# Roots of the norms from GpSimd's power, and a weight split moved from GpSimd to VectorE

**Trace summary.** One profiled execution on the slowest core, in us unless ns is written; L12 is line 12 of the kernel. 1 busy time (PEld: TensorE's weight loads), 2 busy tenths in 40 slices (PEclk: granted clock), 3 DMA queues, 4 the chain that ended last, 5 costly groups with the idle time before them and its releaser, 6 DMA issues.

```text
span 210.5 us, 3931 instructions; the slowest of 8 cores (207.5 to 210.5 us)
## 1 busy us (share of the span) xinstructions
PE 190.5 (91%) x1382; PEld 174.9 (83%) x1382; DVE 151.9 (72%) x319; ACT 128.8 (61%) x310; POOL 82.4 (39%) x78
## 2 busy tenths in 40 slices
PE   7998899998977699999999999959978799999983
PEld 7988799997866599999999999834667798998973
DVE  0627948888757976899986786966497859764783
ACT  2344744832249679972876776762468989855081
POOL 8492090390023500084333307662816467750000
PEclk9999999999999999999999999976999999999999
DMA  5563899915580006989999999999900000000001
GB/s 112 162 218 77 218 237 406 378 76 50 171 230 0 0 3 195 246 263 187 258 207 318 297 290 269 266 220 235 232 23 2 5 0 0 3 0 0 3 0 50
DMA packets 11492, 31.08 MB, mean 148 GB/s; under 512 B 2386, under 2 KB 8082, under 8 KB 8722
## 3 DMA queue, kind: packets, MB, share of 16 engines
q1 hardware_dynamic: 8018, 26.84, 44.4%
q0 software_dynamic: 2560, 3.15, 11.8%
q10 hardware_dynamic: 896, 0.85, 1.5%
HBM read 26.38 MB, written 0.26 MB: 127 GB/s over the span
## 4 chain that ended last, share of the span: by engine, by line
PE 65%; DVE 16%; issue 7%; ACT 6%; DMA 4%; POOL 1%; DVEq 0%; ACTq 0%; POOLq 0%
PE bank L481 26%; PE bank L780 7%; PE bank L594 7%; PE bank L502 6%; PE bank L669 4%; DMA b_sb<-in_b 4%; PE bank L878 3%; ACT ex L389 3%; DVE prob_lo L413 2%; PE bank L378 2%; PE bank L798 2%; PE bank L617 2%; PE bank L563 2%; PE bank L712 2%; DVE eo_s L413 1%
## 5 line engine op out<-in xcount | busy, mean ns | idle before, releaser
L425 POOL TENSOR_TENSOR ex<-ex,row_inv 128x512 f32<-128x512 f32 x20 | 21.3, 1067 | 23.1 <-DVE row_inv L410 23.0
L481 PE MATMUL bank<-slots_sb,ring 128*128 128x128 f32 x256 | 30.0, 275 | 0.0
L481 PEld LDWEIGHTS bank<-slots_sb,ring 128*128 128x128 f32 x256 | 29.3, 192 | 0.0
L780 PE MATMUL bank<-w_s,h_s 128*128 128x256 f32 x192 | 24.9, 286 | 0.6 <-issue 0.6
L416 POOL TENSOR_TENSOR eo_s<-eo_raw,eo_s 128x256 fp32r<-128x256 f32 x7 | 8.3, 1185 | 41.1 <-ACT eo_s L1114 41.1
L780 PEld LDWEIGHTS bank<-w_s,h_s 128*128 128x128 f32 x192 | 23.5, 191 | 1.0 <-issue 1.0
L1103 ACT ACTIVATE ex<-bank,b_sb 128x128 f32<-128x128 f32 x64 | 18.0, 384 | 5.4 <-PE bank L481 5.4
L413 DVE TENSOR_TENSOR w_s<-ring,w_s 128x1024 fp32r<-128x1024 f32 x16 | 19.5, 1219 | 0.5 <-ACT w_s L1054 0.5
L1054 ACT ACTIVATE w_s<-ring 128x1024 fp32r<-128x1024 f32 x16 | 16.9, 1065 | 2.5 <-PE bank L780 2.2
L389 ACT ACTIVATE ex<-bank,neg_max 128x256 f32<-128x256 f32 x32 | 14.9, 474 | 4.0 <-DVE neg_max L404 3.7
L378 PE MATMUL bank<-ident,ex 128*128 128x128 f32 x80 | 12.3, 276 | 4.2 <-DVE prob_lo L413 2.4
(11 more groups left out here) (230 smaller groups left out, 508.9 us busy)
## 6 DMA issues: line engine op xcount, KB each, us to landing
ring<-in_w SPq DMA_DIRECT2D x16, 1024.0 KB, 10.9
k_both<-k POOLq DMA_DIRECT2D x8, 256.0 KB, 10.1
k_low<-k SPq DMA_DIRECT2D x8, 256.0 KB, 10.4
kv_raw<-in_w_kv SPq DMA_DIRECT2D x2, 768.0 KB, 14.3
sT_raw<-in_slotsT SPq DMA_DIRECT2D x1, 1024.0 KB, 6.9
slot_raw<-in_slots SPq DMA_DIRECT2D x1, 1024.0 KB, 16.9
b_sb<-in_b POOLq DMA_DIRECT2D x8, 128.0 KB, 8.8
ring<-in_w_q SPq DMA_DIRECT2D x1, 1024.0 KB, 15.8
```

The source lines that it names most:

```text
L425: nc.gpsimd.tensor_tensor(ex[:, u % 4, :, :], ex[:, u % 4, :, :], row_inv[:, u % 4, :].unsqueeze(2).to_broadcast([P, 2, N]), ALU.mult).the ...
L481: last = nc.tensor.matmul(dst, l, r, start=i == 0, stop=i == len(prods) - 1)
L780: last = nc.tensor.matmul(bank(O0 + e % 2)[:, 0:D], l, r, start=hc == 0 and i == 0, stop=hc == HT - 1 and i == 2)
```

**Old kernel.**

- time, median of 3 runs: 212.16 us (212.15 to 212.48)
- time of the profiled execution: 212.31 us
- span of its slowest cores (2 and 7): 210.5 us
- spans of cores 0 to 7: 207.5, 208.6, 210.5, 209.1, 209.1, 208.3, 209.7, 210.5 us
- mean granted clock of cores 0 to 7: 0.998, 0.998, 0.984, 0.990, 0.990, 0.998, 0.992, 0.984
- TensorE busy on core 7: 190.5 us (91%)
- VectorE, ScalarE, GpSimd busy on core 7: 151.9, 128.8, 82.4 us
- the chain that ended last: TensorE 65%, VectorE 16%, issue 7%, ScalarE 6%, DMA 4%, GpSimd 1%

**Reference program.**

```python
def _layernorm(x, axis=-1, eps=1e-05):
    m = jnp.mean(x, axis=axis, keepdims=True)
    v = jnp.var(x, axis=axis, keepdims=True)
    return (x - m) / jnp.sqrt(v + eps)

def rmsnorm(x, gamma):
    n = jnp.linalg.norm(x, axis=-1, keepdims=True)
    return x / jnp.maximum(n, 1e-12) * SCALE * gamma

x = x + _L0_xattn_ref(_layernorm(x), ctx, ...)     # attention 0, 16 heads of 16
x = x + _L0_ffn_ref(_layernorm(x), ...)            # rmsnorm, soft dispatch to 8 experts, combine
x = x + _L1_xattn_ref(_layernorm(x), ctx, ...)     # attention 1, 16 heads of 64, w_q 256x1024
x = x + _L1_ffn_ref(_layernorm(x), ...)            # token mix with the row before, sigmoid gate
```

**Change tried.** The four norms of activations (not the one of the slots) take their root in another way: VectorE makes the variance, GpSimd raises it to the power -1/2 (`pool_root_guess`), and VectorE refines that once (four steps of its own, the first of which needs no guess). The scaling by ROOT_SCALE goes, and with it one step of the dispatch norm. The low part of `wq1` is made by VectorE behind the norm of attention 1 instead of by GpSimd ahead of it; GpSimd's zeroing of `v1_lo` waits for `eo_last` instead of `eo_part`, and its split of `wo` for the moved split.

```diff
--- before.py
+++ after.py
@@ -51,6 +51,7 @@
         self.v = sb(f"{name}_v", [P, 2, n], F32)
         self.root = sb(f"{name}_root", [P, 3, n], F32)
         self.step = sem(f"{name}_step")
+        self.guess = sem(f"{name}_guess")
 
 
 
@@ -163,6 +164,7 @@
         mu = keep("mu_sb", [P, 2, 2, DT], F32)
         comb_stat = keep("comb_stat", [P, 3, NT], F32)
         ones = keep("ones", [P, 2], F32)
+        root_power = keep("root_power", [P, NT], F32)
         x_norm = Norm(keep, sem, "x_norm", NT)
         r_norm = Norm(keep, sem, "r_norm", NT)
         x2_norm = Norm(keep, sem, "x2_norm", NT)
@@ -462,14 +464,31 @@
                 else:
                     nc.vector.scalar_tensor_tensor(y, p, 1.5, y, ALU.add, ALU.mult).then_inc(r.step, 1)
 
+        def pool_root_guess(pool, r, c):
+
+            pool.wait_ge(r.step, c)
+            nc.gpsimd.tensor_tensor(r.root[:, 0, :], r.v[:, 0, :], root_power[:, :], ALU.pow).then_inc(r.guess, 1)
+
+        def dve_root_from_guess(dve, r, c):
+
+            w, y, p = r.v[:, 0, :], r.root[:, 0, :], r.root[:, 1, :]
+            dve.wait_ge(r.step, c)
+            nc.vector.tensor_scalar(r.v[:, 1, :], w, -0.5, None, ALU.mult).then_inc(r.step, 1)
+            dve.wait_ge(r.guess, 1)
+            nc.vector.tensor_tensor(p, y, y, ALU.mult).then_inc(r.step, 1)
+            dve.wait_ge(r.step, c + 2)
+            nc.vector.tensor_tensor(p, p, r.v[:, 1, :], ALU.mult).then_inc(r.step, 1)
+            dve.wait_ge(r.step, c + 3)
+            nc.vector.scalar_tensor_tensor(y, p, 1.5, y, ALU.add, ALU.mult).then_inc(r.step, 1)
+
         def dve_layernorm(dve, r, x, dst, scale):
 
             dve_stats(dve, r, x)
             dve.wait_ge(r.step, 2)
-            nc.vector.tensor_scalar(r.v[:, 0, :], r.mv[:, :, 1], LN_EPS, ROOT_SCALE * scale ** -2, ALU.add,
+            nc.vector.tensor_scalar(r.v[:, 0, :], r.mv[:, :, 1], LN_EPS, scale ** -2, ALU.add,
                                     ALU.mult).then_inc(r.step, 1)
-            dve_root(dve, r, 3)
-            dve.wait_ge(r.step, 11)
+            dve_root_from_guess(dve, r, 3)
+            dve.wait_ge(r.step, 7)
             for t in range(NT):
                 last = nc.vector.tensor_scalar(dst[:, t, :], x[:, t, :], r.mv[:, t, 0:1], r.root[:, 0, t:t + 1],
                                                ALU.subtract, ALU.mult)
@@ -744,7 +763,7 @@
 
             pe.wait_ge(comb_step, 4)
             pe.wait_ge(cshifted, PAIRS)
-            pe.wait_ge(ones_made, 1)
+            pe.wait_ge(ones_made, 2)
             for t in range(NT):
                 last = nc.tensor.matmul(bank(Y)[:, 2 * t:2 * t + 2], comb_b[:, 0, t * P:t * P + P], ones[:, :], start=True, stop=True)
             last.then_inc(csum_ready, 1)
@@ -826,8 +845,7 @@
                 pe.wait_ge(q1_lo, 2 * (1, 3)[j - 2])
             if j == 0:
                 pe.wait_ge(x2_made, 1)
-                pe.wait_ge(wq_lo, 1)
-                pe.wait_ge(w1_lo, 1)
+                pe.wait_ge(wq_lo, 2)
                 pe.wait_ge(g_lo, lo_of("zT"))
             for i in range(2):
                 cols = slice((2 * j + i) * P, (2 * j + i + 1) * P)
@@ -881,7 +899,7 @@
                 if n >= 8 and n % 2 == 0:
                     p = (n - 8) // 2
                     if p == 0:
-                        pe.wait_ge(w1_lo, 2)
+                        pe.wait_ge(w1_lo, 1)
                         pe.wait_ge(q1_lo, 4)
                     pe_out_proj1(pe, p)
 
@@ -895,7 +913,7 @@
                     last = nc.tensor.transpose(x3T[c][:, t * P:t * P + P], x3n[:, t, c * P:c * P + P], ident[:, :])
                 last.then_inc(x3T_ready, 1)
             pe_keep_clock(T0, 6)
-            pe.wait_ge(w1_lo, 5)
+            pe.wait_ge(w1_lo, 4)
             pe.wait_ge(oT_lo_ready, HP)
 
             for m in range(DT):
@@ -1031,8 +1049,8 @@
 
             full, hi, _ = split_of(name)
             if name[:2] == "wf":
-                act.wait_ge(w1_lo, 2)
-                act.wait_ge(wq_lo, 1)
+                act.wait_ge(w1_lo, 1)
+                act.wait_ge(wq_lo, 2)
                 act.wait_ge(ring_loaded[slot_of(RAW_F)][0], 16 * uses(RAW_F))
             else:
                 act.wait_ge(ring_loaded[slot_of(RAW_QO)]["qo".index(name[1])], 16 * uses(RAW_QO))
@@ -1307,15 +1325,13 @@
 
             nc.vector.tensor_scalar(r.v[:, 1, :], r.mv[:, :, 1], LN_EPS, RMS_FLOOR / D, ALU.add, ALU.mult).then_inc(r.step, 1)
             dve.wait_ge(r.step, 3)
-            nc.vector.tensor_tensor(r.v[:, 1, :], r.v[:, 1, :], r.mv[:, :, 1], ALU.max).then_inc(r.step, 1)
-            dve.wait_ge(r.step, 4)
-            nc.vector.tensor_scalar(r.v[:, 0, :], r.v[:, 1, :], ROOT_SCALE, None, ALU.mult).then_inc(r.step, 1)
+            nc.vector.tensor_tensor(r.v[:, 0, :], r.v[:, 1, :], r.mv[:, :, 1], ALU.max).then_inc(r.step, 1)
             for t in range(NT):
                 last = nc.vector.scalar_tensor_tensor(xc[:, t, :], x1[:, t, :], r.mv[:, t, 0:1], gamma[:, :],
                                                       ALU.subtract, ALU.mult)
             last.then_inc(xc_made, 1)
-            dve_root(dve, r, 5)
-            dve.wait_ge(r.step, 13)
+            dve_root_from_guess(dve, r, 4)
+            dve.wait_ge(r.step, 8)
             dve.wait_ge(xc_made, 1)
             for t in range(NT):
                 last = nc.vector.tensor_scalar(xr[:, t, :], xc[:, t, :], r.root[:, 0, t:t + 1], None, ALU.mult)
@@ -1358,9 +1374,9 @@
                 if j == 1:
                     dve_unit_lo(dve, U_SLOT + 3)
 
-        def dve_wq0_lo(dve):
-            full, hi, lo = split_of("wq0")
-            dve.wait_ge(w1_hi, SPLITS.index("wq0") + 1)
+        def dve_wq_lo(dve, name):
+            full, hi, lo = split_of(name)
+            dve.wait_ge(w1_hi, SPLITS.index(name) + 1)
             dve_lo(lo, full, hi).then_inc(wq_lo, 1)
 
         def dve_experts(dve):
@@ -1393,7 +1409,7 @@
                 if e + 1 < E:
                     w2_lo_of(e + 1, 0)
                 else:
-                    dve_wq0_lo(dve)
+                    dve_wq_lo(dve, "wq0")
                 dve.wait_ge(eo_part, e + 1)
                 dve.wait_ge(b2_loaded[e % 2], 16 * (e // 2 + 1))
                 at_least(dve, eo_lo_made, e - 1)
@@ -1414,6 +1430,7 @@
             last.then_inc(x2_made, 1)
             dve.wait_ge(x2_made, 1)
             dve_layernorm(dve, x2_norm, x2, xn, HD1 ** -0.5).then_inc(xn_made, 1)
+            dve_wq_lo(dve, "wq1")
             for name in ("zT", "vp0", "vp1", "vp2"):
                 dve_task_lo(dve, name)
             dve_q1_lo(dve, 0)
@@ -1444,7 +1461,7 @@
         def dve_mix(dve):
             dve.wait_ge(oproj_done, OG + HP)
             dve.wait_ge(x2_biased, 1)
-            dve.wait_ge(w1_lo, 5)
+            dve.wait_ge(w1_lo, 4)
             nc.vector.memset(part[:, :, :, 0:1], 0.0).then_inc(part_zero, 1)
             nc.vector.tensor_tensor(x3[:, :, :], halves(bank(Y)), x2_bias[:, :, :], ALU.add).then_inc(sum_taken, 1)
             dve.wait_ge(sum_taken, 2)
@@ -1518,8 +1535,12 @@
                                     pattern=[[-1, P]], channel_multiplier=1).then_inc(consts_made, 1)
             pool.wait_ge(consts_made, 2)
             nc.gpsimd.memset(ones[:, :], 1.0).then_inc(ones_made, 1)
+            nc.gpsimd.memset(root_power[:, :], -0.5).then_inc(ones_made, 1)
+            pool.wait_ge(ones_made, 2)
             nc.gpsimd.memset(rows[:, :, :, :].rearrange("p i a n -> p (i a n)").bitcast(F32), 0.0).then_inc(rows_zero, 1)
             nc.gpsimd.memset(mask_row.bitcast(F32), 0.0).then_inc(mask_zero, 1)
+            pool_root_guess(pool, x_norm, 3)
+            pool.wait_ge(x_norm.guess, 1)
             for i in range(2):
                 r = slice(HR - HR * i, P - HR * i)
                 at_least(pool, mask_zero if i == 0 else kpad_zero, 1)
@@ -1551,6 +1572,7 @@
             nc.gpsimd.memset(v1_hi[:, :, :, 1, :].bitcast(F32), 0.0).then_inc(v1_hi_zero, 1)
             pool_b2(pool, 0)
             pool_b2(pool, 1)
+            pool_root_guess(pool, r_norm, 4)
             pool.wait_ge(xr_hi_made, 1)
             pool_lo(xr_lo[:, :, :], xr[:, :, :], xr_hi[:, :, :]).then_inc(xr_lo_made, 1)
             pool_unit_norm(pool, U_SLOT)
@@ -1574,10 +1596,10 @@
 
             pool.wait_ge(w2_lo, 2 * E)
             pool_k_both(pool, 1)
-            pool_split1(pool, "wq1")
-            pool.wait_ge(eo_part, E)
+            pool.wait_ge(eo_last, 1)
             nc.gpsimd.memset(v1_lo[:, :, :, 1, :].bitcast(F32), 0.0).then_inc(v1_lo_zero, 1)
-            pool.wait_ge(xn_made, 2)
+            pool_root_guess(pool, x2_norm, 3)
+            pool.wait_ge(wq_lo, 2)
             pool_split1(pool, "wo")
             pool.wait_ge(x2_made, 1)
             nc.gpsimd.tensor_tensor(x2_bias[:, :, :], x2[:, :, :], b_out[:, :].unsqueeze(1).to_broadcast([P, NT, D]),
@@ -1586,6 +1608,7 @@
                 pool_unit_norm(pool, U_HEAD1 + n)
                 if 8 <= n < 11:
                     pool_split1(pool, f"wf{n - 8}")
```

(1 more changed line is left out.)

**Effect.** Faster: a run takes 1.4% less time than it did.

The change made the kernel faster: 209.36 us (208.61 to 209.51, 4 runs) against 212.16 us (211.39 to 212.48, 4 runs), a ratio of 0.9858 with a 95% interval of 0.9835 to 0.9881. Measured a second time on another chip, the ratio was 0.9849 (0.9831 to 0.9867). Executions in which a die ran at a lower clock are left out of every time and ratio, which on the chip of the first four experiments leaves one execution of each kernel, so the mean span of all cores whose clock was over 0.95 (the undisturbed cores) is set beside it.

What follows compares the result with a forecast made beforehand. TensorE's wait for the last expert's low output and the norms' root steps were taken as the bound: span 208.6 - 2.4 - 0.3 - 1.0 = 204.9, plus 1.8 to time = 206.7, plus 0.5 for later waits = 207.2 us, range 205.4 to 209.4.

Steps and rivals of the forecast that it cites:

- the dispatch norm: Norm in the dispatch stage: power behind the two xc operations, one earlier step gone, about 1.0 us off the chain.
- the norm of attention 1: Layernorm after the experts: the new root saves perhaps 0.3 us, since the projections then fill the time.
- the last expert's subtraction: End of experts: 2.83 us VectorE subtraction beside GpSimd's query-weight split; moving the split takes 2.4 us from the chain.
- what later waits take back: Allowance added to the forecast time for later waits, none named: 0.5 us.
- the first norm: Norm at the kernel's start: has 0.8 us of slack, no gain counted.
- the last stage: Before the last stage 4.47 us of clock-keeping matmuls fill the time; a shorter root gives nearly nothing.
- the slow power: GpSimd power taking some 5 us on 128x2: last three norms each grow about 4 us, 218 us; chance of slower 0.04.

Runs made afterwards that it cites:

- the first four experiments: Changed kernel with k_low earlier 207.63 us, or k_pad zeroed first 210.23; kernel before with only the wq1 split moved 211.91, or only the roots changed 210.78.
- the halves: Kernel before with only the wq1 split moved to VectorE (211.91 us), and kernel before with only the roots changed (210.78 us).

**Why the time fell, and why by less than was forecast.**

The forecast was 207.2 us with a range of 205.4 to 209.4; 209.36 us lies at the very end of that range. The direction and the mechanism of the gain were right, the size was not: 5.0 us were forecast, 2.8 came.

**Main cause of the gain: the last expert's subtraction no longer runs beside a GpSimd split.** It fell from 2.83 to 0.43 us, exactly the 2.4 us that the forecast counted for it. TensorE's wait before the last combine fell from about 2.5 us to about 0.1, and the v projections behind it ran at full clock on all eight cores (6.34 us on core 7, where they had taken 8.36 us at a granted clock of 0.69). Two kernels measured on one chip show what this is worth by itself. With all roots as before, only this split moved, and the next obstacle (the transfers of k_low, told below) issued earlier, the ratio was 0.9841 (0.9810 to 0.9872), and the mean span of the cores fell by 3.3 us. With only those transfers issued earlier it was 0.9984 (0.9970 to 0.9998), with no change of mean span (209.14 against 209.15 us).

The size of the slowdown reads like exclusion: the slowed subtraction ended at 139.80 us, 0.28 us after GpSimd's instruction at 139.52, and the slowed scaling of xn in the changed kernel ended 0.15 us after the zeroing of k_pad. The Trainium skill says so in "SBUF — State Buffer", section "Who interferes with whom": VectorE and GpSimd share a pair of ports to SBUF, and a VectorE instruction with two SBUF inputs contends with a GpSimd instruction that reads SBUF, not with one that only writes it. By the same section `tensor_scalar` can enter a two-port mode, and in that mode it contends with GpSimd. The traces agree with each of these: 2.83 against 0.43 us for a subtraction beside a subtraction, 3.27 against 0.74 us for a `tensor_scalar` beside a zeroing, and 0.16 us, as elsewhere, for a `tensor_tensor` step on 128x2 elements beside that same zeroing. The same section has whichever issues first hold the ports; here the VectorE instruction is recorded as starting at 136.97 us, 0.16 us ahead of GpSimd's, and was still the one held off, so the recorded start doesn't tell which one wins.

**The term that was mis-sized most: what later waits take back.** The forecast set 0.5 us aside for it and didn't ask which wait. The runs show 2.5 us for this and the start together: with k_low issued earlier and k_pad zeroed first the kernel took 206.78 us, beside 209.27 us for the change on the same chip. Most of it was taken from the slowest cores, which set the time: over 206 us of span were 13 of 40 cores with the change, and 1 of 32 with both repairs, while the mean span fell by only 0.9 us.

The larger part is the wait for k_low, the low part of attention 1's keys, which is copied within SBUF. Those transfers were issued at 134 us, behind the low part of the last expert's second weight, which was just early enough for a kernel whose first scores began at 150.3 to 153.3 us. With the change the scores could begin 2 to 5.5 us earlier, TensorE waited up to 2.30 us until the transfers had landed, and on two cores it then ran the first scores at 0.59 to 0.69 of its clock. Issuing them when the last hidden products are done, about 6 us sooner, gave 207.63 us with no core over 205.8 us; zeroing k_pad first instead gave 210.23 us, with 7 of 36 cores over 206 us and waits for k_low of up to 1.93 us. These are one execution each on one chip, and the two mean spans are close (204.75 and 205.08 us), so the order of the two losses is shown by the waits and the slow cores, and their sizes only roughly. The trace before could have warned of it: core 6, with a warmer clock than the slowest core, already waited 0.64 us for k_low:

```profile
152.40 0.36 PE L481 MATMUL bank<-k_both,q 128*128 128x256 f32 x1 [0.64 <-DMA k_low<-k]
```

The slack of every other input of the stage, not only of those that the change touches, belonged into the sum.

**Missed: the start.** The forecast had the first norm off the chain with 0.8 us of slack and looked only at its length. It missed that GpSimd now waits for the variance ahead of the zeroing of k_pad, which so moves beside the scaling of xn (3.27 us instead of 0.74). TensorE then waited up to 1.64 us for xn, where before the change, and with the zeroing put first again, it waited on no core. The transposes of xn started at 10.7 to 12.5 us instead of 10.2 to 11.3. With the zeroing first the roots alone are worth 0.9 us of mean span and a ratio of 0.9941 (0.9921 to 0.9961); without that, on another chip, they were worth 0.2 us.

**Mis-sized: the dispatch norm.** 1.0 us was forecast to leave the chain. The norm did shorten by 0.9 us (2.62 us instead of 3.56 from the moments to its end), but from the sum of attention 0 to the transposes it is 4.98 us instead of 5.53: 0.55 us. TensorE's key projections, 5.18 us long and issued ahead of the transposes, became the last to end. The trace before had the limit in it, as the idle time of TensorE ahead of the transposes (core 3, before and after):

```profile
58.90 0.63 PE L496 MATMUL bank<-ident,xr 128*128 128x128 f32 x4 [0.39 <-DVE xr L1321]
58.57 0.60 PE L515 MATMUL bank<-ident,xr 128*128 128x128 f32 x4
```

That left little more than those 0.39 us to any shorter norm.

**Right:** in the norm of attention 1 the root saved 0.26 us, where 0.3 was forecast. In the last stage it saved 0.24 us, where nearly nothing was, as the clock-keeping matmuls (4.46 us, unchanged) fill the time. The power took 0.70 to 0.90 us on 128x2 elements, so the slow power that was named as the way to the other side didn't come.

**Luck in the sum:** before its 0.5 us for later waits the forecast had 206.7 us, and with both obstacles removed 206.78 us was measured. Part of that agreement is chance: the dispatch norm gave 0.45 us less than its term, the last stage 0.24 us more, and the early transfers alone took 0.6 us from the median time (211.74 against 212.30 us).

**Open:** k_low landed about 1.5 us later with the split alone (151.3 to 151.6 us on most cores) than with the whole change (148.9 to 150.6), although it was issued within 0.8 us of the same time. Since these are two chips, and the wait differs between cores of one execution too (0 to 3.2 us), this wasn't settled, and with it not why the halves, run without their repairs, add up to less than the whole (1.1 and 0.2 us of mean span against 3.8). With the repairs they do add up: ratios 0.9841 and 0.9941 make 0.978, and 0.9761 (0.9719 to 0.9803) was measured.

**What to carry to other kernels.**

Before counting a gain at a join, list when each input of the next stage arrives, transfers too, and take the gain only up to the next one; a wait of 0.6 us on one core in eight is that next one announcing itself. When an engine is made to wait for a value early in its program, look at what it did there before and beside whose work it will now run. Here a VectorE subtraction beside a GpSimd subtraction took 6.6 times as long, and a scaling beside a zeroing 4.4 times. And when two halves of a change are tested one by one, take each half's obstacle out first, or it looks like next to nothing (1.1 and 0.2 us of mean span here, 3.3 and 0.9 without the obstacles). Compare each run with the kernel before on its own chip: one chip here had it at 210.87 us, another at 212.30.

**What the runs showed of the hardware beyond that.**

A GpSimd instruction that only writes (the zeroing of k_pad) held off even a VectorE `tensor_scalar` on 128x2 elements, which then took 1.82 us instead of 0.17, while a `tensor_tensor` of that size beside it took its usual 0.16. A wait of TensorE of 2.3 us was followed by a stretch at a granted clock of 0.59 on one core, and one of 3.18 us on a core of a later execution by none (1.00), so the length of a wait alone doesn't foretell the cooling. Transfers within SBUF, listed at 256 KB each, took up to 13.3 us from issue to landing in the changed kernel. With four of the eight issued 6 us sooner they took up to 17.0 us, so an earlier issue did not bring as much earlier a landing.
